# A transformer block with attention and routed experts on eight cores: new instruction orders, and the input in halves

### What does this kernel compute?

```python
xn = _layernorm(x, axis=-1)
# attention
q, k, v = (einsum('btc,chd->bhtd', xn, m) for m in (query_mat, key_mat, value_mat))
w = einsum('bhtd,bhzd->bhtz', q, k) * d_k ** 0.5
w = softmax(where(causal, w, -inf), axis=-1)
attn = einsum('btc,cz->btz', merged(einsum('bhtz,bhzd->bhtd', w, v)), linear_m1)
# experts
shared = gelu(xn @ ws1 + bs1) @ ws2 + bs2
vals, idx = top_k(softmax(xn @ Wr + br), 3)
routed = sum over the 31 experts of gate * (gelu(xn @ W1 + B1) @ W2 + B2)
return x + attn + (shared + routed + xn)
```

### What was edited?

Three things change. The order strings of all engines are new. The host lays `x` out with partitions first, the statistics and the normalisation go by halves of 4 tiles, and the part of `wv` that the SyncE queue carried is issued from ScalarE's. The mask is zeroed by VectorE before the statistics, and 18 filler products (and one more between the turns of the halves) start behind it instead of 10 behind the finished mask; the transfers that clear `xs` are issued after those of `wm` and `b2`, not before.

```diff
-        DVE_TILES, ACT_TILES, POOL_TILES = (0, 1, 2, 4), (3, 5, 6), (7,)
+        DVE_TILES, ACT_TILES, POOL_TILES = (0, 1, 4, 5), (2, 6), (3, 7)
         PE_ORDER = """
-            t6:-1 v15:+1 t5:-1 a0:-1 k0:+1 a2:-1 gt t1:-1 t4:-1 sc1 sc0 k1:+1 q:+1 t8:-1 a6:-1 a5:-1 a1:-1 v2 xtb
-            a3:-1 v14 tc:-8 v0 t9:-1 t7:-1 upa sc3:+1 xtc lg:+2 v9 v1:+1 v3 a8:-1 upb v10:+1 a4:-1 v5:+2 out:-2 upc
-            dna dnb xta:+1 v6:+1 dnc v8:+1 a9:-1 rk:+1 a7:-1 v7:+2 t2 v4:+1 v11:+2 t0 sc2:+1 v12:+2 v13:+1 ov:+1 t3"""
+            v8 out:-3 v13 v11:-1 v15 dnb:-1 dnc:-1 k0:+1 k1:+1 t9:-2 a4:-2 a6:-2 rk a2:-2 v5:+1 a7:-2 a9:-2 v1:+1
+            a8:-2 sc2 v10 t1:-1 t5:-1 q:+1 t0:-1 t3:-1 tc:-8 v4:+1 ov sc1 sc0 t6:-1 lg:+2 v0 t2:-1 v14 xta a0:-1 a1:-1
+            a5:-1 a3:-1 t8:-1 v6 v3:+1 xtb t7:-1 v7 t4:-1 upa gt xtc sc3:+1 upb dna upc v2:+1 v9:+1 v12:+1"""
...
-            sp.dma_start(x_sb[:, 0:SLOTS, :], x_tiles[:, 0:SLOTS, :]).then_inc(x_in[0], DMA)
+            sp.dma_start(x_sb[:, 0:SLOTS, :], x[:, 0:SLOTS, :]).then_inc(x_in[0], DMA)
             load_weights(sp, 1)
-            load_weights(sp, 2)
...
+            for start in (V_EARLY.start, V_LATE.start):
+                sp.wait_ge(w_split[PART_OF[V_, start]], 1)
+            sp.dma_start(wm_raw...).then_inc(wm_in, DMA)
+            sp.dma_start(b2_sb[:, :], b2).then_inc(b2_in, DMA)
             sp.wait_ge(zeros_made, 1)
             for n in range(CLEARS):
                 ...
-            for start in (V_EARLY.start, V_LATE.start):
-                ...
...
-            pe.wait_ge(consts_made, 4)
-            keep_busy(10)
+            pe.wait_ge(mask_zeroed, 1)
+            keep_busy(18)
+            pe.wait_ge(consts_made, 2)
             turn_x(0)
+            keep_busy(1)
             turn_x(1)
...
-            normalise()
+            deviations(0)
+            round_weights(0)
+            normalise(0)
+            deviations(1)
+            round_weights(1)
+            normalise(1)
...
+            nc.vector.memset(mask[:, :], 0.0).then_inc(mask_zeroed, 1)
             statistics(0)
-            statistics(1).then_inc(stats_made, 1)
-            dve.wait_ge(stats_made, 1)
-            variance()
-            normalise()
+            statistics(1)
+            for c in range(2):
+                inverse_deviations(c)
+                normalise(c)
...
-        own = np.ascontiguousarray(tiles[core // 2, key_order(core)].reshape(T, C))
+        own = np.ascontiguousarray(tiles[core // 2, key_order(core)].transpose(1, 0, 2))
```

More of the change, by code:

```diff
@@ L37, in build @@
 def build(nc, x, other_bias, wq, wk, wv, wm, w12, b2, wr, br, out, xs, ys):
-    T, C = x.shape
-    KT = T // P
+    KT, C = x.shape[1:]
+    T = KT * P
     SLOTS = KT // 2
@@ L210, in build @@
         eps_made = sem("eps_made")
+        mask_zeroed = sem("mask_zeroed")
         mask_made = sem("mask_made")
@@ L215, in build @@
         dve_step = sem("dve_step")
-        stats_made = sem("stats_made")
         shift_made = sem("shift_made")
@@ L284, in build @@
+            a5:-1 a3:-1 t8:-1 v6 v3:+1 xtb t7:-1 v7 t4:-1 upa gt xtc sc3:+1 upb dna upc v2:+1 v9:+1 v12:+1"""
         ACT_ORDER = """
-            xea:-1 ex30:-1 ve8:-1 ve7 rw3:+1 wr:-2 ve11 cp:-3 ex31:-1 ve12 ve4:-1 e3:-2 e6:-2 rw4:+1 e5:-2 hik0 rw5:+1
-            ve5:+1 ve10 ve13:-1 ex21:-1 eg:+1 e1:-2 ex20:-1 ge:-1 hik1 hiq e8:-2 ve15 ex00:-1 ex01:-1 ex10:-1 ex11:-1
-            ve0:-1 gea:-1 geb:-1 gec:-1 tb:-1 ve9:-1 ve1 ve6"""
+            hik1:-4 rw3:+1 ve11:-6 ex30:-5 cp:-7 e1:-6 ve10:-5 ve9:-3 e5:-6 ve12:-3 hiq:-4 ex21:-5 e3:-6 ve0:-5 wr:-6
@@ L288, in build @@
+            eg ve4:-1 ve14:-5 ex20:-5 ve1:-1 ve2:-2 e6:-6 ve8:-3 rw5:+1 ex31:-5 xea:-5 e8:-6 ge:-5 ex10:-5 gea:-5
+            geb:-5 gec:-5 tb:-5 ex01:-5 ve15:-3 ex00:-5 rw4:+2 ve13:-3 ex11:-5 hik0:-3 ve5:+1 ve3:-2"""
         DVE_ORDER = """
-            e2:-1 gl:+1 of e0:-1 lw:-2 cm:-8 og iv3 mx21 mx20 pl lok0:+1 sh:+1 af:+1 e4:-1 pm ac:-8 mx10 mx01 mx00
-            lok1:+1 loq:+1 xeb mx11 ve14 e9:-1 iv2 ch:+1 ve2 e7:-1 iv0 mx30:+1 xec ci:+1 mx31:+1 add:-2 yea iv1 ve3
-            yeb yec"""
+            e0:-1 pm lw:-2 mx01 mx00 e2:-1 mx10 ac:-8 mx11 ve6 iv2 xeb iv3 e7:-1 e4:-1 ve7 xec mx31:+1 ch:+1 yea gl:+2
@@ L292, in build @@
+            add:-2 yeb yec e9:-1 mx30:+1 ci:+1 cm:-7 sh:+2 iv1 lok0:+2 lok1:+2 af:+2 of:+1 mx20:+1 og:+1 mx21:+1 pl:+1
+            iv0 loq:+2"""
         POOL_ORDER = """
-            gb11:-7 st7:-1 st11:-1 gb3:-8 lv3:+1 gb0:-7 gd9:-6 gb4:-7 sl21:-1 sl20:-1 st5:-1 st4:-2 lv5:+1 gb1:-7
-            gb6:-7 st10:-2 sl00:-1 st6:-2 gd8:-4 sl11:-1 gd2:-4 sl10:-1 st9:-1 gd0:-4 sl01:-1 gb2:-7 lv4:+2 sl31
-            gb9:-7 wl:-1 gd3:-4 sl30 gd4:-5 gb7:-7 gb10:-6 st2 st8 gd5:-5 gd7:-4 rs:-1 gd1:-4 st1:-1 st0:-1 gb8:-6
@@ L296, in build @@
-            gd10:-4 gb5:-6 gd6:-5 st3"""
+            sl30:-1 st11:-2 gb4:-7 gd3:-4 gb7:-7 st2:-1 st1:-1 st8:-1 gd4:-4 st7:-2 st10 wl:-2 gd2:-4 gd6:-4 lv3:+1
+            gd5:-5 gb6:-7 lv4:+1 sl10:-1 gb9:-6 gb8:-7 st6:-1 gb5:-6 gd7:-5 lv5:+1 gb10:-6 sl00:-1 sl01:-1 sl11:-1
+            gd9:-4 st5:+1 st0 rs:-2 gb3:-7 st9:-1 gb11:-6 st4:-1 gd1:-3 gb2:-6 gd0:-4 gd10:-4 gd8:-5 gb1:-6 sl31
+            st3:-1 sl20 sl21 gb0:-6"""
         FIRST_GROUP, GROUPS, GROUP = 2, 4, "abc"
@@ L344, in freed, with of_half @@
             return bank_freed[number], sum(bank_number(at) == number for at in range(AT[key] + 1))
+        def of_half(tiles, c):
+            return [n for n in tiles if n // SLOTS == c]
         def own_columns(t):
@@ L386, in load_weights @@
             engine.dma_start(w_raw[:, w, cols], (wk, wq, wv)[w][:, cols]).then_inc(w_in[n], DMA)
-        x_tiles = x.rearrange("(n p) c -> p n c", p=P)
         block = ctx.enter_context(nc.Block())
@@ L426, in _ @@
                 load_weights(sp, n)
+            for start in (V_EARLY.start, V_LATE.start):
+                sp.wait_ge(w_split[PART_OF[V_, start]], 1)
+            sp.dma_start(wm_raw.rearrange("p (n z) -> p n z", z=C), wm.rearrange("(n p) z -> p n z", p=P)).then_inc(wm_in, DMA)
+            sp.dma_start(b2_sb[:, :], b2).then_inc(b2_in, DMA)
             sp.wait_ge(zeros_made, 1)
@@ L432, in _ @@
                 sp.dma_start(xs[:, first:end, :].rearrange("p t c -> p (t c)"), zeros[:, 0:(end - first) * C]).then_inc(xs_cleared, DMA)
-            for start in (V_EARLY.start, V_LATE.start):
-                sp.wait_ge(w_split[PART_OF[V_, start]], 1)
-            sp.dma_start(wm_raw.rearrange("p (n z) -> p n z", z=C), wm.rearrange("(n p) z -> p n z", p=P)).then_inc(wm_in, DMA)
-            sp.dma_start(b2_sb[:, :], b2).then_inc(b2_in, DMA)
             for q in range(W_RING):
@@ L467, in _ @@
                                base=0, pattern=[[-1, P]], channel_multiplier=1).then_inc(consts_made, 1)
-            pool.memset(mask[:, :], 0.0).then_inc(consts_made, 1)
-            pool.wait_ge(consts_made, 3)
+            pool.wait_ge(mask_zeroed, 1)
             own = mask[:, T - 2 * P:T - P]
@@ L534, in gather_back @@
                                         bass.IndirectOffsetOnAxis(ap=row_u[:, n:n + 1], axis=0)).then_inc(results_back, DMA)
[L536 to L541, removed]
+            for c in range(2):
+                pool.wait_ge(rstd_made, c + 1)
+                for n in of_half(POOL_TILES, c):
+                    nc.gpsimd.tensor_scalar(xn[:, n, :], x_sb[:, n, :], moments[:, n, 0:1], rstd[:, n:n + 1],
+                                            ALU.subtract, ALU.mult).then_inc(normed[c], 1)
+                lower_weights(c)
+            lower_weights(2)
             for c in range(2):
@@ L815, in _, with deviations, normalise @@
         def _(act):
-            act.dma_start(x_sb[:, SLOTS:KT, :], x_tiles[:, SLOTS:KT, :]).then_inc(x_in[1], DMA)
+            act.dma_start(x_sb[:, SLOTS:KT, :], x[:, SLOTS:KT, :]).then_inc(x_in[1], DMA)
             load_weights(act, 0)
-            def normalise():
-                act.wait_ge(shift_made, 1)
-                for n in ACT_TILES:
+            load_weights(act, 2)
+            def deviations(c):
+                cols = slice(c * SLOTS, (c + 1) * SLOTS)
+                act.wait_ge(var_ready, c + 1)
+                nc.scalar.activation(std[:, cols], moments[:, cols, 1], ACT.Sqrt, bias=eps[:, 0:1]).then_inc(std_ready, 1)
+            def normalise(c):
+                act.wait_ge(shift_made, c + 1)
+                for n in of_half(ACT_TILES, c):
                     nc.scalar.activation(xn[:, n, :], x_sb[:, n, :], ACT.Identity, scale=rstd[:, n:n + 1],
@@ L899, in _ @@
             load_table(ACT.Sqrt)
-            act.wait_ge(var_ready, 1)
             act.wait_ge(eps_made, 1)
-            nc.scalar.activation(std[:, :], moments[:, :, 1], ACT.Sqrt, bias=eps[:, 0:1]).then_inc(std_ready, 1)
+            deviations(0)
             round_weights(0)
+            normalise(0)
+            deviations(1)
             round_weights(1)
-            normalise()
+            normalise(1)
             high_x(0)
```

(18 more changed lines are left out.)

### What does the profiler show before the change?

One profiled execution on the slowest core, in us unless ns is written; L12 is line 12 of the kernel. 1 busy time (PEld: TensorE's weight loads), 2 busy tenths in 40 slices (PEclk: granted clock), 3 DMA queues, 4 the chain that ended last, 5 costly groups with the idle time before them and its releaser, 6 DMA issues.

```text
span 217.7 us, 3907 instructions; the slowest of 8 cores (211.3 to 217.7 us)
## 1 busy us (share of the span) xinstructions
PE 199.1 (91%) x1425; PEld 142.5 (65%) x1425; DVE 139.1 (64%) x352; ACT 136.8 (63%) x299; POOL 102.4 (47%) x129
## 2 busy tenths in 40 slices
PE   4395989778999999999999999999999999999991
PEld 1073856546676667786778767696778776776760
DVE  0543657998677667356676767556756857964952
ACT  2268338586874776656866777686885766584501
POOL 8141800379988804034040883335540586887200
PEclk9958599999999999999999999999999999999997
DMA  5695089001001402156011714021300311001001
GB/s 112 163 415 207 1 228 370 14 36 38 15 14 38 142 15 54 47 170 241 3 49 49 237 56 124 24 96 51 97 0 3 122 36 39 24 24 27 0 0 50
DMA packets 9938, 18.66 MB, mean 86 GB/s; under 512 B 1728, under 2 KB 4704, under 8 KB 9664
## 3 DMA queue, kind: packets, MB, share of 16 engines
q1 hardware_dynamic: 7808, 14.94, 20.7%
q0 software_dynamic: 1296, 3.02, 4.7%
q10 hardware_dynamic: 816, 0.46, 0.7%
HBM read 11.87 MB, written 6.55 MB: 85 GB/s over the span
## 4 chain that ended last, share of the span: by engine, by line
PE 83%; DVE 5%; ACT 3%; DMA 3%; POOL 3%; issue 1%; DVEq 0%
PE o_ps L678 19%; PE ring L656 18%; PE scores L643 13%; PE ring L760 5%; PE ring L747 5%; DMA x_sb<-x 3%; PE ring L605 3%; PE ring L734 3%; POOL xs L517 2%; PE ring L610 2%; PE ring L606 2%; PE ring L692 2%; PE ring L619 1%; PE ring L620 1%; PE ring L621 1%
## 5 line engine op out<-in xcount | busy, mean ns | idle before, releaser
L502 POOL TENSOR_SCALAR probs<-probs,row_inv 128x1024 f32<-128x1024 f32 (+3 forms) x64 | 50.3, 797 | 69.1 <-DVE row_inv L1006 68.5
L1001 DVE CUSTOM_DVE_ANT_0 probs<-scores,mask 128x1024 f32<-128x1024 f32 (+3 forms) x64 | 50.2, 817 | 11.4 <-PE scores L643 11.4
L866 ACT ACTIVATE probs<-probs,neg_max 128x1024 f32<-128x1024 f32 (+3 forms) x64 | 52.6, 825 | 7.4 <-DVE neg_max L1001 7.4
L678 PE MATMUL o_ps<-turned,v_all 128*64 128x256 f32 (+1 forms) x384 | 44.8, 356 | 0.0
L656 PE MATMUL ring<-ident,probs 128*128 128x128 f32 x320 | 43.2, 278 | 0.8 <-POOL probs L502 0.8
L656 PEld LDWEIGHTS ring<-ident,probs 128*128 128x128 f32 x320 | 34.8, 140 | 11.9 <-issue 8.5
L643 PE MATMUL scores<-k_parts,q_parts 64*128 64x512 f32 (+1 forms) x288 | 34.4, 370 | 0.0
L1010 DVE COPY turned<-ring 128x512 f32<-128x512 f32 x40 | 26.5, 685 | 12.2 <-PE ring L656 12.2
L643 PEld LDWEIGHTS scores<-k_parts,q_parts 64*128 64x128 f32 x288 | 24.1, 184 | 8.1 <-issue 4.0
L678 PEld LDWEIGHTS o_ps<-turned,v_all 128*64 128x64 f32 x384 | 21.2, 136 | 12.1 <-issue 8.4
L836 ACT ACTIVATE turned<-ring 128x512 f32<-128x512 f32 x40 | 22.3, 596 | 9.6 <-PE ring L656 9.6
(11 more groups left out here) (151 smaller groups left out, 262.6 us busy)
## 6 DMA issues: line engine op xcount, KB each, us to landing
w_ring<-w SPq DMA_DIRECT2D x7, 514.0 KB, 9.9
tokens<-xs SPq DMA_DIRECT2D x10, 256.0 KB, 2.7
xs<-w_ring SPq DMA_DIRECT2D x2, 1024.0 KB, 10.2
ys<-xn SPq DMA_DIRECT2D x7, 256.0 KB, 2.3
ys<-third_result SPq DMA_DIRECT2D x3, 256.0 KB, 2.0
xs<-w_ring SPq DMA_DIRECT2D x1, 640.0 KB, 11.7
w_raw<-wv SPq DMA_DIRECT2D x2, 256.0 KB, 8.7
w_raw<-wm SPq DMA_DIRECT2D x1, 512.0 KB, 7.4
```

Of the source, the lines that this page charges most:

```text
L502: nc.gpsimd.tensor_scalar(at, at, row_inv[:, pair % 2, i:i + 1], 1.0, ALU.mult, ALU.mult).then_inc(scaled[s], 1)
L678: last = nc.tensor.matmul(o_ps[h * DK:(h + 1) * DK, s * P:(s + count) * P], v_all[:, j, pair * P + h * DK:pair * P + (h + 1) * DK], turned ...
L866: nc.scalar.activation(probs_of(pair, s, h), probs_of(pair, s, h), ACT.Exp, bias=neg_max[:, pair % 2, i:i + 1], scale=-1.0, accum_out=row_ ...
L1001: nc.vector.tensor_tensor_reduce(probs_of(pair, s, h), score_bank(s, h), mask[:, T - width:T], -1.0, -2 * NEG, ALU.add, ALU.min, neg_max[: ...
```

### How fast was the old version?

| what | value |
|---|---|
| time, median of 3 runs | 220.16 us (217.96 to 221.26) |
| the profiled execution | 219.49 us; span of its slowest core 217.7 us |
| spans of the 8 cores | 211.3 to 217.7 us |
| TensorE (matmul) busy | 199.1 us, 91% of the span |
| VectorE, ScalarE, GpSimd busy | 139.1, 136.8, 102.4 us |
| the chain that ended last | PE 83%, DVE 5%, ACT 3%, DMA 3%, POOL 3% |
| granted TensorE clock, 0 to 10 us | 1.00 |
| granted TensorE clock, 10 to 13, 13 to 16, 16 to 20, 20 to 25 us | 0.57, 0.50, 0.84, 0.57 |
| TensorE busy in 205 to 218 us | 8.21 us |

### What was predicted before the run?

The prediction took TensorE, never at rest between 50 and 205 us, to bound the kernel. Its terms gave 220.2 - 8.6 - 3.0 + 2.0 = 210.6 us; it forecast 210.5 us, range 203.5 to 216.5.

### Did it help?

The kernel now needs 3.7% less time.

The changed kernel takes 211.12 us (median of four runs, 210.56 to 211.8) against 219.44 us before (now the median of four runs too), a ratio of 0.9629 with a 95% interval of 0.9585 to 0.9672: 8.3 us less. Medians here are over all runs; in some runs half of the chip ran slower at a lower granted clock, and the ratios leave those out. The profiled execution took 211.8 us, its slowest core 210.0 us. TensorE is busy 190.5 us where it was busy 199.1, although it runs nine filler products more (unused products that only keep it busy).

What follows compares the result with a forecast made beforehand.

Steps and rivals of the forecast that it cites:

- the rival: In the follow-up opening one block of `a` products: better-placed waits help, not alternation; within 1 us of the changed kernel; no chance given.
- The term of 8.6 us for the runs: In TensorE's order over eight rounds: 36 separate half-array runs go, at 0.24 us each, saving 8.6 us.
- The term of 3.0 us for the start: At the kernel's start: x by halves and in longer lines saves 1.5 us, filler keeping the clock up another 1.5.
- The term of 2.0 us for new waits: On the ring of three banks: bunched turns and `a` products, in which copying engines idle, cost 2 us back.
- the bad case of 228 us: In eight rounds: bunches make TensorE wait some 2.5 us each, 20 us against 11.6 gained; chance of slower 0.08.

### Why was the prediction right, and where its steps missed?

The forecast was 210.5 us (203.5 to 216.5), and the changed kernel took 211.12 against 219.44 before (ratio 0.9629, 0.9585 to 0.9672). The direction, the size and the main mechanism held; the start did not. That the two times lie 0.6 us apart is in part luck: the forecast took 9.6 us off 220.2, and the change took 8.3 off 219.44.

**The main cause: fewer alternations between half-array and full-array products.** TensorE was busy without a pause through the middle of the kernel (40.00 of 40.00 us from 80 to 120), and each run of half-array products that stood alone lengthened its own products and the full-array ones around it. The new order has 40 such runs for 70. From start to start, waits left out, the time in `a` products fell from 41.6 to 37.3 us and that in full-array products from 105.4 to 101.1; score products stayed at 32.7. That is 8.7 us. The new orders put alone into the old kernel gave 211.27 us (0.9646). With one block of four `a` steps spread again over the same stretch of TensorE's list, no other engine touched and only 0.7 us more of waits, the gain was gone: 220.6 us, a ratio of 1.001 to the kernel before. Joining runs in the old order took 2.8 us out of the body (from the first score product to the last product). So the rival, that the order helps by better-placed waits, falls: the changed kernel waits more than the old one. By the Trainium skill, page "TensorEngine Tiling (Array Packing)", section Tiling Modes, changing the tiling mode drains TensorE, while changing only the tile does not. The traces agree that a change costs time: four `a` products alone take 0.58 us to the next start, so 2.3 for four such runs, and sixteen together 1.88. What the engine does in that time is not shown.

**The term of 8.6 us for the runs: right, and in both of its factors nearly.** I counted ten runs a round with expert work and seven without, against four each, 36 fewer. That count takes an `a` run and the scores right beside it as one run; counted so in the timelines, it is 34 fewer (68 and 34). Counted apart, it is 30 (70 and 40), since six of the new blocks of `a` stand next to scores, and only two of the old. I priced one at 0.24 us, from 0.14 on the `a` side and 0.10 on the first full-array product behind it. Measured: 8.7 / 34 = 0.26, or 8.7 / 30 = 0.29 counted apart. One part was not in my price: a full-array product also takes longer when a half-array one follows. In the kernel before, a turn of probabilities takes 0.11 us to the next start within its group, 0.20 as the last ahead of an `a` product, and 0.17 as the first behind one (medians over all cores). Nor is the price a constant. Counted apart, it was 0.24 when 14 runs were joined, 0.26 (6.3 / 24) when one block was opened, and 0.40 (8.8 / 22) when the other was opened into the shortest pieces.

**The term of 3.0 us for the start: the step that failed.** The new start alone, with the old orders, gave 217.70 us against 218.94, so 1.1 us. I expected 1.5 us from x, by halves and in longer lines, and 1.5 us from a clock kept up by more filler. I read the late arrival of x from the slowest core, where TensorE's first turn started at 11.3 us; on the median core it was 8.9 before and 8.8 after. What improved is mostly the unlucky core. In the three profiled executions with the old start the latest first score product stood at 26.3 to 28.6 us, and in four with the new start and no other filler at 23.6 to 25.5; before and after themselves, the latest moved from 28.6 to 25.1 and the median one by 1.0.

The clock was lost all the same. The longer filler kept it at 1.00 for the first nine projection products on all eight cores, but five of the eight had that before; only the three whose projections started last (0.50 to 0.64) had anything to gain. Behind those products TensorE stood idle for 2.55 us on every core, before and after, until the low half of the routing weights was made. In the kernel after the granted clock then fell to 0.50, on six of the eight cores within a microsecond of the first routing product and on two some 2.5 us behind it, through several microseconds of v products (0.43 us apart, not 0.23). Eleven fillers in that gap kept it at 1.00 and took the kernel to 208.86 us, 0.9471 of before. The idea of a filler was right; a second one was needed in the later gap.

**The term of 2.0 us for new waits: right in size, wrong in place.** Waits in the body rose from 4.5 to 7.0 us on the median core. I had put them on the ring of three banks in every round. New are 2.8 us for row maxima ahead of three groups of score products, all before 50 us, and 1.0 us near 191 us for the combined expert results; the waits for copies of v fell from 2.5 to 1.1 us. Between 60 and 180 us four of the eight cores wait for nothing, so five ring users in a row do no harm there, and the bad case of 228 us had no footing. The other four cores stop near 119 us for 1.5 to 1.9 us (last section). That the size came out near 2 us is therefore luck.

**The sum.** 8.7 + 1.1 - 2.5 = 7.3 us, where 8.3 were measured. The two parts taken alone give 7.7 and 1.1 us, 8.8 together. These agree within the intervals of the runs, about a microsecond each.

### What carries over to other kernels?

Where TensorE bounds a kernel and some products use half of its rows or columns, count the runs in TensorE's order and group them: here a run was worth 0.24 to 0.40 us. Group only as far as the copies between them allow, since a product put close behind the turn that it reads waited up to 0.8 us each time. Filler products in the first gap do not carry over a later one: here the gap right ahead of the dense work needed its own. And read the start on all cores, not on the slowest one.

### What was not expected of the hardware?

**Late signals from TensorE, on one half of the chip.** On core 3 of the kernel after, TensorE waits 1.8 us at 120.3 us for a copy. VectorE and ScalarE had both stood still, though by the timeline the scores for VectorE had been worked by 116.8 us. Timeline of the engines, core 3 (the bracket: idle before, releaser):

```profile
119.56 0.96 DVE L1013 CUSTOM_DVE_ANT_0 probs<-scores,mask 128x768 f32<-128x768 f32 x1 [3.65 <-remote]
119.65 1.09 ACT L845 ACTIVATE turned<-ring 128x512 f32<-128x512 f32 x2 [2.48 <-PE ring L611]
120.30 1.15 PE L657 MATMUL ring<-ident,probs 128*128 128x128 f32 x8 [1.80 <-ACT turned L845]
```

and the same step on core 5, where it does not happen:

```profile
115.09 0.96 DVE L1013 CUSTOM_DVE_ANT_0 probs<-scores,mask 128x768 f32<-128x768 f32 x1 [0.90 <-PE scores L644]
```

The semaphore events of the trace say what the two engines waited for: TensorE itself, whose ends in the profile are modelled. On core 5 the signal of those score products comes 0.02 us behind their modelled end (115.07 us). On core 3 it comes at 119.53 us for a modelled end of 116.77, and the signals of the three groups behind it, with modelled ends from 117.37 to 118.50, all come between 119.63 and 119.74. VectorE starts 0.03 us behind the first of them. Why TensorE's signals came up to 2.8 us late is open.

In the kernel after, cores 0 to 3 have bodies of 180.3 to 182.2 us and cores 4 to 7 of 178.0 to 178.8; with the orders alone it is cores 4 to 7 that are longer (180.5 to 182.9 against 177.9 to 178.7). That is neither the orders' doing nor that of a core's data: signals 0.7 to 5 us behind the modelled end stand on cores 4 to 7 alone in all four kernels run on one chip, and on cores 0 to 3 alone in the two run on another and in the kernels before and after (3 to 22 of 243 signals on each of those cores, none on the others). So it goes with one half of a chip, at the same granted clock (0.981 and 0.980 in the halves of the kernel after). The old orders have the late signals too; two of those four cores have bodies 1.6 to 1.8 us longer than the rest before, though that the signals are the reason is not shown. With the new orders the stop near 119 us costs the launch some 2 to 3 us. No run tests its cause.

**The filler in the gap.** 2.55 us of idle TensorE ahead of dense work cost more than its length: filling them with unused products brought the first scores 3.1 us forward on the median core, as the useful products behind them then ran at a granted clock of 1.00 and not 0.50.
